# A transformer layer on one core: first group's maxima sent in two halves, its fetch moved between stores, and one shared 32 KB buffer that takes the output stage's inputs during attention

### What does this kernel compute?

```python
# first half: x = layernorm(x + linear_attention(x))
xn = rmsnorm(x, w_ln1)
kv_lat, q_lat = xn @ W_kvd, xn @ W_qd
k = (kv_lat @ W_ku).reshape(B, S, NH, HH); q = (q_lat @ W_qu).reshape(B, S, NH, HH)
v = (kv_lat @ W_vu).reshape(B, S, NH, HD)
q_rope = (q_lat @ W_ropeq)...; k_rope = (xn @ W_ropek)...      # rotated by cos, sin
kk = concatenate([k, k_rope]); qq = concatenate([q, q_rope])   # 16 heads, 16 wide
scores = einsum('bqhd,bkhd->bhqk', qq, kk) * HD ** -0.5        # causal mask
x = x + (softmax(scores) @ v).reshape(B, S, H) @ W_o
x = x + moe(rmsnorm(x, w_ln2))     # one shared and seven routed experts, top 2
return layernorm(x_in + x)
```

### Which lines change?

Group 0 of batch 0 is fetched between batch 1's and batch 2's stores, group 1 between batch 2's and batch 3's, group 2 behind batch 3's. The maxima of the first group are split, transposed and sent in two halves (query tiles 0 to 3, needed by steps 0 to 3, and tiles 4 to 7), and the first score step waits for the first half alone. A buffer of 32 KB per partition (`qf` of the linear attention) lives through the whole program: the projections' `xT` and `part` lie in it, then the inputs of the output stage, then tiles of the experts. The inputs of the output stage (first block of y, W_o, router weights, the shared expert's weights) are issued in the last batch's attention behind its second group.

```diff
@@ latent_projections, sync
+        early(sp, 0)
         batch(B - 2, True)
-        early(sp)
+        early(sp, 1)
         batch(B - 1, True)
+        early(sp, 2)
@@ softmax_attention
-    def load_first(sp):
-        sp.wait_ge(const_ready, 8)
-        for i in range(NG):
-            sp.dma_start(ks[i][QK_ROWS:ROWS], ones[:]...).then_inc(ones_ready, DMA)
-        for g in range(3):
-            load(sp, 0, g)
+    def load_first(sp, g):
+        load(sp, 0, g)
+        if g == 1:
+            sp.wait_ge(const_ready, 10)
+            for i in range(NG):
+                sp.dma_start(ks[i][QK_ROWS:ROWS], ones[:]...).then_inc(ones_ready, DMA)
@@ sync
         for g in range(NG):
             group(B - 1, g, True)
+            if g == 1:
+                sp.wait_ge(y_out[0], NG * DMA + 1)
+                inputs.load(sp)
@@ gpsimd
-        negate(0, 0, 0)
+        first_parts = nb[0][:].rearrange("p c n -> p (c n)").rearrange("p (x j c i) -> p x c j i", x=2, j=GH, c=3)
+        pool.wait_ge(max_used, FIRST_UNITS + 2)
+        parts(0, slice(0, MCOLS), slice(0, ST // 2), [first_parts[:, 0, c] for c in range(3)], neg_step, lambda n: n)
+        pool.wait_ge(mx_ready, 1)
+        parts(0, slice(MCOLS, GH * ST), slice(ST // 2, ST), [first_parts[:, 1, c] for c in range(3)], neg_step, lambda n: 5 + n)
@@ scalar
+        def send_first(half, src, landed):
+            tiles = slice(half * HALF, half * HALF + HALF)
+            for j in range(GH):
+                at = (half * GH + j) * 12
+                act.dma_start(qs[0][QK_ROWS:ROWS, j, tiles], src[at:at + 12, :]).then_inc(landed, DMA)
+        act.wait_ge(mt_ready, 1)
+        nc.scalar.copy(mt[1][:], psM[0:QK_ROWS, 0, 0:P]).then_inc(mt_copied, 1)
+        act.wait_ge(mt_copied, 1)
+        send_first(0, mt[1], m_half_in)
         copy_maxima(0, -1)
-        act.wait_ge(mt_copied, 1)
-        for part in range(3):
-            act.dma_start(qs[0][QK_ROWS + part:...], mt[0][part * 32:(part + 1) * 32, :]).then_inc(m_in, DMA)
+        act.wait_ge(mt_copied, 2)
+        send_first(1, mt[0], m_in)
@@ tensor
         for u in range(UN):
+            if u == FIRST_UNITS + 4:
+                pe.wait_ge(neg_step, 5)
+                pe.wait_ge(max_used, FIRST_UNITS + 5)
+                pe.matmul(psM[0:QK_ROWS, 0, 0:P], nb[0][:]..., ident[:], start=True, stop=True).then_inc(mt_ready, 1)
             unit(0, 0, u)
...
-                if k == 0:
-                    pe.wait_ge(m_in, at(b, g, 3 * DMA, 3 * DMA))
+                if first and g == 0 and k == 0:
+                    pe.wait_ge(m_half_in, GH * DMA)
+                if k == (4 if first and g == 0 else 0):
+                    pe.wait_ge(m_in, at(b, g, 3 * DMA, GH * DMA))
@@ output_inputs, new
+    def load(sp):
+        sp.dma_start(yT, y_dram...[0]).then_inc(y_in, DMA)
+        sp.dma_start(wo, W_o...).then_inc(w_in, DMA)
+        sp.dma_start(wr, W_router...).then_inc(w_in, DMA)
+        sp.dma_start(ln2, w_ln2...).then_inc(w_in, DMA)
+        sp.dma_start(rb, routing_bias...).then_inc(w_in, DMA)
+        for j, w in enumerate((Wg_s, Wu_s, Wd_s)):
+            sp.dma_start(w_raw[:, 0, j], w...).then_inc(raw_in[0], DMA)
@@ output_and_router, sync
-            sp.dma_start(yT[:], ...[0]).then_inc(y_in, DMA)
             sp.dma_start(acc[:, 0:TT, :], rows(x1, 0)).then_inc(x1_in[0], DMA)
-            sp.dma_start(wo[:], ...); wr, ln2, rb the same
-            load_w(0)
+            load_w(1)
             load_y(1)
             sp.dma_start(acc[:, TT:2 * TT, :], rows(x1, 1)).then_inc(x1_in[1], DMA)
-            load_w(1)
```

More of the change, by code:

```diff
@@ L36, with linear_attention @@
 DMA = 16
-def linear_attention(nc, x, Wq, bq, Wk, bk, Wv, bv, Wo, bo, x1, kf, res, st_done, ahead):
+def linear_attention(nc, x, Wq, bq, Wk, bk, Wv, bv, Wo, bo, x1, kf, res, st_done, ahead, qf):
     XW = D + 1
@@ L541 @@
 VW = 32
-Latent = namedtuple("Latent", "sync gpsimd scalar vector tensor act_rel dve_rel l_ready")
+Latent = namedtuple("Latent", "sync gpsimd scalar vector tensor act_rel dve_rel l_ready turn")
 Ahead = namedtuple("Ahead", "tiles sems sync gpsimd squares norm weights normalise")
@@ L644, in latent_inputs, with latent_projections @@
                  sync, gpsimd, squares, norm, weights, normalise)
-def latent_projections(nc, x1, qp, kp, v_dram, ctx, ring_ctx, spare, res, st_done, ahead):
+def latent_projections(nc, x1, qp, kp, v_dram, ctx, ring_ctx, spare, res, st_done, ahead, flat):
     K, KR, Q, QR = range(4)
@@ L665, in latent_projections @@
     x_in, rope_in, const_ready, w_ready, pe_done, rms_step, xn_ready = ahead.sems
-    xT = sb("xnT", [P, DC, S])
+    xT = flat[:, 6 * S:8 * S].rearrange("p (c s) -> p c s", s=S)
     lat = sb("lat", [P, S])
@@ L670, in latent_projections @@
     t1, t2 = (spare[:, 2, 2 * i:2 * i + 2].rearrange("p h t -> p (h t)") for i in range(2))
-    part = sb("part", [P, 4, 3, S], BF16)
+    part = flat[:, 0:6 * S].bitcast(BF16).rearrange("p (j i s) -> p j i s", i=3, s=S)
     vs = sb("vs", [P, NG, ST, GH, VW])
@@ L723, in gpsimd @@
     def gpsimd(pool, early):
-        pool.memset(vs[:], 0.0).then_inc(vs_ready, 1)
-        pool.wait_ge(vs_ready, 1)
-        pool.memset(vs[:, :, :, :, MHD], 1.0).then_inc(vs_ready, 1)
+        pool.memset(vs[:], 0.0).then_inc(const_ready, 1)
+        pool.wait_ge(const_ready, 8)
+        pool.memset(vs[:, :, :, :, MHD], 1.0).then_inc(const_ready, 1)
         def batch(b, last):
@@ L747, in scalar @@
         transposed(0)
-        act.wait_ge(vs_ready, 2)
+        act.wait_ge(const_ready, 9)
         def high(b, j, src):
@@ L881, in tensor @@
         batch(B - 1, True)
-    return Latent(sync, gpsimd, scalar, vector, tensor, act_rel, dve_rel, l_ready)
+    return Latent(sync, gpsimd, scalar, vector, tensor, act_rel, dve_rel, l_ready, turn)
 def rope_table():
@@ L914, in softmax_attention @@
     LOAD = 7 * DMA
+    FIRST_UNITS = sum(1 for i, jj, part in Y_UNITS if i < ST // 2)
+    MCOLS = GH * ST // 2
     def at(b, g, per, n):
@@ L951, in softmax_attention @@
     load_in = [sem(f"load_in{i}") for i in range(NG)]
-    m_in = sem("m_in")
+    m_in, m_half_in = sem("m_in"), sem("m_half_in")
     clear_ready, cleared = sem("clear_ready"), sem("cleared")
@@ L993, in store_maxima @@
         def store_maxima(b, g):
-            sp.wait_ge(mt_copied, at(b, g, 1, 2))
+            sp.wait_ge(mt_copied, at(b, g, 1, 3))
             dst, src = qs[(g + 1) % NG], mt[(g + 1) % 2]
@@ L1002, in store_y @@
             sp.wait_ge(y_copied, at(b, g, 2, qh + 1))
-            sp.sem_inc(y_turn, 1)
+            sp.sem_inc(latent.turn, 1)
             sp.dma_start(y_dram[b, qh, g], yb[qh][:]).then_inc(y_out[qh], DMA)
@@ L1045, in prepare @@
         pool.memset(ones[:], 1.0).then_inc(const_ready, 1)
+        for i in range(2):
+            pool.memset(nb[i][:], 0.0).then_inc(const_ready, 1)
     def gpsimd(pool):
@@ L1050, in done @@
             def done(n):
-                return at(b, g, 5, n)
+                return at(b, g, 5, 5 + n)
             pool.wait_ge(mx_ready, at(b, g, 1, 1))
[L1053 to L1062, removed]
-        negate(0, 0, 0)
+            out = [nb[par][:, c].rearrange("p (j i) -> p j i", j=GH) for c in range(3)]
@@ new lines, in negate, with parts, by_head @@
+            parts(par, slice(0, GH * ST), slice(0, ST), out, neg_step, done)
+        def parts(par, cols, tiles, out, step, done):
+            def by_head(t):
+                return t[:, cols].rearrange("p (j i) -> p j i", j=GH)
+            minus, rest, none = by_head(neg[par]), by_head(rem[par]), by_head(zero)
+            pool.tensor_tensor(minus, none, mx[par][:, 0, tiles].rearrange("p i j -> p j i"), ALU.subtract).then_inc(step, 1)
+            pool.wait_ge(step, done(1))
+            pool.tensor_tensor(out[HI], minus, none, ALU.add).then_inc(step, 1)
+            pool.wait_ge(step, done(2))
+            pool.tensor_tensor(rest, minus, out[HI], ALU.subtract).then_inc(step, 1)
+            pool.wait_ge(step, done(3))
+            pool.tensor_tensor(out[MID], rest, none, ALU.add).then_inc(step, 1)
+            pool.wait_ge(step, done(4))
+            pool.tensor_tensor(out[LO], rest, out[MID], ALU.subtract).then_inc(step, 1)
@@ L1082, in unit @@
             if u == 0 and not (isinstance(b, int) and b == 0 and g < 2):
-                dve.wait_ge(neg_step, at(b, g - 2, 5, 1))
+                dve.wait_ge(neg_step, at(b, g - 2, 5, 6))
             w = P * (i + 1) - HALF * part if part == i // 4 else HALF
@@ L1118, in copy_maxima @@
             par = (g + 1) % 2
-            act.wait_ge(mt_ready, at(b, g, 1, 2))
+            act.wait_ge(mt_ready, at(b, g, 1, 3))
             nc.scalar.copy(mt[par][:], psM[0:QK_ROWS, 0, 0:P]).then_inc(mt_copied, 1)
@@ L1159, in tensor @@
         pe.sem_inc(pv_done, 3)
-        pe.wait_ge(const_ready, 7)
+        pe.wait_ge(const_ready, 10)
         pe.wait_ge(latent.act_rel, 5 * B)
@@ L1173, in unit @@
             if u == (4 if b == 0 and g == 1 else 6) and not (b == 0 and g == 0):
```

(134 more changed lines are left out.)

18 lines of the change are left out of this document (7 added, 11 removed).

### Where does the old version spend its time?

How to read it: one execution, slowest core, us unless ns; L and a number is a source line. 1 busy time by engine, 2 the same in 40 slices (tenths; PEclk the granted TensorE clock), 3 DMA queues, 4 the chain that set the end, 5 groups by cost and what they waited for, 6 DMA issues and landing times. The chain is left out here.

```text
span 1675.7 us, 25951 instructions
## 1 busy us (share of the span) xinstructions
PE 1484.9 (89%) x8924; PEld 999.3 (60%) x8924; DVE 1018.9 (61%) x1829; ACT 755.4 (45%) x1771; POOL 323.5 (19%) x399
## 2 busy tenths in 40 slices
PE   6899999999998686589999999986967889999993
PEld 5677777787786443234444444432336767888882
DVE  6637528428334579667777777664415756658776
ACT  3512412422321243047777777754744433555543
POOL 3100100100010334000000000000006567305236
PEclk9999999999998888589999999997989879999997
DMA  4000100100101275542423424381035514435434
GB/s 141 26 26 1 50 25 0 50 25 0 51 13 49 78 260 183 154 138 72 110 76 88 99 69 105 86 274 43 21 132 170 167 50 138 158 105 173 137 100 128
DMA packets 101542, 157.95 MB, mean 94 GB/s; under 512 B 14348, under 2 KB 76172, under 8 KB 97852
## 3 DMA queue, kind: packets, MB, share of 16 engines
q1 hardware_dynamic: 95148, 139.75, 27.7%
q0 software_dynamic: 6144, 16.79, 3.2%
q10 hardware_dynamic: 144, 0.02, 0.0%
HBM read 89.97 MB, written 66.06 MB: 93 GB/s over the span
## 5 line engine op out<-in xcount | busy, mean ns | idle before, releaser
L1086 DVE TENSOR_REDUCE sm_mx<-sm_psMax 128x2 f32<-128x1024 f32 (+3 forms) x384 | 354.1, 954 | 161.6 <-PE sm_psMax L1180 82.7
L1143 ACT ACTIVATE pt<-sm_psS 128x512 f32<-128x512 f32 (+3 forms) x768 | 340.3, 494 | 163.8 <-PE sm_psS L1237 127.5
L1234 PE MATMUL sm_psS<-sm_qs,sm_ks 99*128 99x512 bf16 (+3 forms) x768 | 229.1, 331 | 29.8 <-DMA sm_qs<-sm_mt 26.7
L1177 PE MATMUL sm_psMax<-sm_ks,sm_qs 96*128 96x512 bf16 (+3 forms) x768 | 215.9, 344 | 27.6 <-DMA sm_vp<-v_rows 21.8
L1234 PEld LDWEIGHTS sm_psS<-sm_qs,sm_ks 99*128 99x128 bf16 x768 | 72.5, 97 | 192.8 <-ACT pt L1143 122.1
L1218 PE MATMUL sm_psO<-pt,sm_vp 128*32 128x512 f32 (+3 forms) x1536 | 163.7, 499 | 0.4 <-ACT sm_yb L1125 0.4
L1177 PEld LDWEIGHTS sm_psMax<-sm_ks,sm_qs 96*128 96x128 bf16 x768 | 73.1, 101 | 84.0 <-issue 27.4
L527 PE MATMUL psX<-kx,qf 128*128 128x256 f32 x512 | 116.5, 390 | 0.0
L475 PE MATMUL psX<-xs,kf 128*128 128x257 f32 x512 | 115.9, 380 | 0.0
L527 PEld LDWEIGHTS psX<-kx,qf 128*128 128x128 f32 x512 | 100.3, 196 | 15.2
L1237 PE MATMUL sm_psS<-sm_mask_t,sm_ident 128*128 128x128 bf16 x512 | 108.0, 221 | 0.0
(11 more groups left out here) (263 smaller groups left out, 2842.7 us busy)
## 6 DMA issues: line engine op xcount, KB each, us to landing
x_slots<-sm_clear SPq DMA_DIRECT2D x2, 4864.0 KB, 21.6
ex_xg<-x_slots SPq DMA_DIRECT2D x76, 128.0 KB, 2.1
y_slots<-ex_y_rows SPq DMA_DIRECT2D x76, 128.0 KB
v_rows<-lp_vs SPq DMA_DIRECT2D x4, 2048.0 KB, 10.6
sm_vp<-v_rows SPq DMA_DIRECT2D x16, 512.0 KB
y_cols<-sm_yb SPq DMA_DIRECT2D x32, 256.0 KB, 3.7
rt_yT<-y_cols SPq DMA_DIRECT2D x8, 1024.0 KB, 6.0
k_parts<-lp_part SPq DMA_DIRECT2D x24, 256.0 KB, 2.4
```

The costliest lines, as they stand in the source:

```text
L1086: dve.tensor_reduce(mx[par][:, part, i, 2 * jj:2 * jj + 2], psA[u % 2][:, :, 0:w], AX.X, ALU.max).then_inc(max_used, 1)
L1143: nc.scalar.activation(pt[:, k % 3, j, 0:n], psB[(k * GH + j) % 3][:, 0:n], ACT.Exp).then_inc(e_ready, 1)
L1177: last = pe.matmul(psA[u % 2][:, a, 0:w], q[0:QK_ROWS, j, i * P:(i + 1) * P], kk[0:QK_ROWS, j, part * HALF:part * HALF + w], start=True, s ...
L1234: done = pe.matmul(psB[(k * GH + j) % 3][:, 0:n], ks[g][:, j, i * P:(i + 1) * P], qs[g][:, j, q0:q0 + n], start=True, stop=not diagonal)
```

### How fast was the old version?

| what | value |
|---|---|
| median of three runs | 1676.43 us (1674.55 to 1677.23) |
| profiled execution, its own time | 1677.47 us |
| its span | 1675.7 us |
| PE busy | 1484.9 us, 89% |
| DVE busy | 1018.9 us, 61% |
| ACT busy | 755.4 us, 45% |
| POOL busy | 323.5 us, 19% |
| mean granted TensorE clock | 0.934 of full speed |
| PE idle before the maxima's scores (line 1177) | 27.6 us, of it 21.8 released by the fetch of v |
| PE idle before the second pass of scores (line 1234) | 29.8 us, of it 26.7 released by the maxima's transfer |

### Faster or slower?

The edit saved 1.4% of the run time.

The changed kernel takes 1651.59 us (median of four runs, 1650.65 to 1656.36) against 1675.49 us (four runs, 1674.02 to 1677.23) for the kernel before beside it: a ratio of 0.9863, 95% interval 0.9841 to 0.9885. By the medians it is 23.9 us less, by the ratio 23.0. A second timing of the same changed kernel gave 0.9858 (0.9836 to 0.9880). The profiled execution spans 1648.9 us against 1675.7 us.

The account below looks back on a forecast made before the run. The prediction took three seams where nothing else can run to be on the path that sets the end: 1676.4 - 11.0 - 5.2 - 7.3 = 1652.9 us. With about one microsecond off the gain it forecast 1654 us, 80% range 1648 to 1663.

Parts of the forecast that it names:

- first seam: Projections to attention: fetching the first group earlier removes DVE's idle time, 11.0 us, not PE's 21.8 us.
- Second seam: First maxima to first score step: sending the first half earlier removes PE's 5.61 us wait, less a 0.44 us stall; net 5.2 us.
- third seam: Attention to output: with inputs loaded during attention, DVE can begin near 1237.2 instead of 1244.51, gaining 7.3 us.
- The microsecond taken off for contention: Projections: about one microsecond of the gain is lost because the early fetch competes with the projections' stores.
- The strongest way to a slower kernel: Projections: early fetch delays batch 2's stores, batches 2 and 3 wait for part buffers, time near 1681 us; slower chance 0.03.

### Why was the prediction right?

The forecast was 1654 us from a sum of 1652.9, with a gain of 23.5 us in three terms (11.0, 5.2 and 7.3), less about one for contention. The kernel took 1651.59 us, 23.9 us under the kernel before (ratio 0.9863, 0.9841 to 0.9885).

**The main cause** is that three waits for transfers, each at a place where no other work could run, are gone. Between the same points of the two profiles the first seam (projections to attention) took 10.9 us less, the second (first maxima to first score step) 5.1 and the third (attention to output block) 7.5. Each was put back by itself in the changed kernel, which has a ratio of 0.986 to the kernel before: with the three fetches back together between batch 2's and batch 3's stores the ratio was 0.9897, with the first score step made to wait for both halves of the maxima 0.9889, with the output inputs issued after the barrier 0.9898. On 1677.6 us of the kernel before these are 6.2, 4.9 and 6.4 us (differences to 0.986). The fourth part, 4.9 us by a ratio of 0.9971 (0.9957 to 0.9984), came when the four small transfers that write rows of ones, which stood ahead of the first fetch, were moved behind the second one in the kernel before. Together 22.4 us, of the 23.5 us that 0.986 stands for. By the intervals each of the three differences is uncertain by 4 to 6 us, so this close sum is partly luck; what ties each part to its cause is the wait that came back with it in the trace (6.60 us of DVE, 5.60 us of PE, and DVE's start 8.12 us into the block instead of 0.88).

Another cause would be TensorE's clock, whose mean grant was 0.934 before and 0.941 after. It is at work in the third seam, as said below. In the first two it adds nothing: PE was busy 81.88 us before and 81.86 after from the projections to the first reduction, and 28.02 and 28.09 us from there to the first score step. So the time that went there is idle time.

**First seam, DVE's idle time and not PE's.** The prediction took 11.0 us, DVE's wait, and not the 21.78 us for which PE stood idle, since DVE still had the projections to finish. That held: the stretch fell by 10.92 us, and PE still idles 10.89 us there. Two details were wrong. The prediction had PE fill both score buffers ahead, while DVE works; in the trace PE waits for DVE, whose attention program marks the buffers free (line 1095), and starts its first unit at 672.09 as DVE's last cast of the projections begins at 671.91. It costs nothing that the view shows, since DVE reduces from 672.71. And the whole 11.0 us was put down to the fetch's place between the stores. With the old order put back and the transfers of ones left behind group 1's fetch, DVE idled 6.60 us; with those transfers moved alone in the kernel before, it idled 6.88 instead of 11.00. So 4.1 to 4.4 us of this term belonged to four transfers of 24 KB that stood in front of the fetch in the same queue, and 6.6 to 6.9 us to its place. The right sum thus rests on two causes of which the prediction named one. Of the 4.1 us, 3.20 are the time that the four spent in the queue; the rest is a quicker landing, 26.2 us from the fetch's issue to PE's release instead of 27.2, the cause of which was not tried.

**The microsecond taken off for contention did not appear.** The windows of the two traces show how much more the transfer engines had to do while batch 2 was projected (columns: PE, PEld, DVE, ACT and POOL busy with counts, granted clock, DMA share, GB/s). The kernel before:

```profile
626.00:655.00 29.00, 22.18 (x66) 12.34 (x65) 24.30 (x27) 10.61 (x18) 12.38 (x8) 0.88 0.55 214
```

The changed kernel:

```profile
626.00:655.00 29.00, 21.85 (x69) 12.72 (x67) 25.16 (x27) 9.99 (x10) 10.88 (x6) 0.88 0.82 264
```

The share went from 0.55 to 0.82, and from PE's first row of the projections to the start of DVE's last cast it took 114.33 us against 114.35. So the fetch cost the projections nothing that can be seen. The strongest way to a slower kernel, in which the projections stall behind the fetch, did not happen at all.

**Second seam.** Predicted 5.2 us, found 5.11. With the first step made to wait for the second half too, PE waited 5.60 us again, so the split earned it, and not lighter traffic beside the transfer. The second half is late for step 0 and in time for step 4, where PE shows no wait for a transfer. The prediction had the first half sent about twelve units of maxima earlier; by the code it is transposed after 12 units and the second after 28, sixteen earlier, and in the trace it is issued 17.6 us earlier (683.99 against 701.57). The extra transposition cost the small stall that was taken from the old one: PE waits 0.44 us at 684.10.

**Third seam.** Predicted 7.3 us from DVE starting near 1.9 us into the block instead of 9.24; it started at 0.88, an 8.36 us earlier start. Of that the block kept 7.51 us in the profiled pair, 1.44 us being waited for at the second block of y. The same code varies here, and with it the granted clock: with the inputs early the block took 118.97, 120.01, 121.84, 121.10 and 120.90 us in five profiles (mean 120.6) at a granted clock of 0.85, 0.83, 0.81, 0.83 and 0.83, with them late 126.48, 125.56 and 130.87 (mean 127.6) at 0.82, 0.81 and 0.79. The means differ by 7.1 us, or by 5.5 us without the slowest of the eight; the timings gave 6.4. So the term of 7.3 us was right within this spread, perhaps one or two microseconds too large, and that the profiled pair shows 7.51 is partly luck in the clock: PE was busy 94.68 us in this block before and 92.35 after.

What stays open: the 0.74 us by which attention itself was shorter in the profiled pair. Over all eight profiles that stretch took 510.15 to 511.32 us, and no single part of the change goes with it.

### What carries over to other kernels?

Where a wait for a transfer stands at the seam of two stages, its worth is the idle time of the engine that runs out of other work last; here DVE's 11.0 us, while PE's 21.8 us could not be had. Look in the row of the queue at what is issued ahead of the transfer that is waited for: four small transfers ahead of a fetch cost 4.9 us of 1678 (ratio 0.9971) at no need. Where a stage waits for a whole set of small results but uses only a part of it first, that part can be sent as soon as it is complete, and the wait goes, provided that the rest lands before it is needed. And a gain of a few microseconds read from one pair of profiles can be half chance: the same code differed by over 2 us between profiles ahead of the change and by 1.9 us in the output block.

### What did the runs show of the hardware?

- Four transfers of 3 KB each, issued by ACT from 703.54 and in the queue for 3.04 us, released PE only at 713.63: 7 us after the last was issued, at a DMA share of 0.15. In the kernel before, three transfers of 8 KB with batch 3's stores beside them released it 6.8 us after their last issue, at a share of 0.49. What this time consists of was not tried.
- A fetch of one group, issued from 655 directly behind six stores of 256 KB and with the next group's fetch behind it, landed near 681 in two kernels (PE released at 681.08 and 681.55), 26 us after its first issue.
- Matmuls of 512 columns that start every 0.43 us (512 columns at 1.2 GHz) go over to one every 0.23 us at a different moment in each run of the same work: at 24.82 us in the run before, at 22.26 and 22.71 us in two runs of the changed kernel. The granted clock of the profile reads 1.00 on both sides and does not show it. By 560 us the timelines were 2.3 and 1.9 us apart. In a further profile, of the kernel with the transfers of ones moved, the projections start 3.7 us earlier than in the kernel before; it also lacks a stretch of lower clock (granted 1.00 from 400 to 430 us, instead of 0.94). The Trainium skill, "TensorE: Matmul & The Clock Gate", section "What's actually happening", says that the length of this first stretch differs from run to run; the traces agree.
- In the 33 us of maxima ahead of the first score step the granted clock was 0.50 throughout in the kernel before, and so it was in the changed one from 672 to 705.8, where PE had idled 10.9 us before it and not 21.8. Both had PE stop for DVE every few units there.
